# Second cross attention of a two-layer decoder: the output projection inside the attention's stage

**Profiler page.** How to read it: one execution, slowest core, us unless ns; L and a number is a source line. 1 busy time by engine, 2 the same in 40 slices (tenths; PEclk the granted TensorE clock), 3 DMA queues, 4 the chain that set the end, 5 groups by cost and what they waited for, 6 DMA issues and landing times. The chain is left out here.

```text
span 2477.7 us, 47145 instructions
## 1 busy us (share of the span) xinstructions
PE 2231.0 (90%) x16750; PEld 1759.6 (71%) x16756; DVE 1593.3 (64%) x2669; ACT 1186.3 (48%) x2264; POOL 1029.2 (42%) x707
## 2 busy tenths in 40 slices
PE   5699999999997799988998999999999998888866
PEld 2677777777774688866777688888888876666644
DVE  5367777777777333335423688888888884566663
ACT  2355656565653233322313666676666663233242
POOL 5168888888885000000100354455455451111320
PEclk8699999999996999989999999999999999899989
DMA  3000000001000221103303100000000001211200
GB/s 115 5 23 28 28 28 2 28 28 48 2 2 2 82 68 58 61 19 83 88 5 125 31 18 11 28 28 14 16 28 26 2 1 68 60 46 38 90 1 17
DMA packets 106424, 89.86 MB, mean 36 GB/s; under 512 B 33104, under 2 KB 86624, under 8 KB 106224
## 3 DMA queue, kind: packets, MB, share of 16 engines
q1 hardware_dynamic: 105936, 87.21, 11.6%
q0 software_dynamic: 288, 0.00, 0.0%
HBM read 86.15 MB, written 1.05 MB: 35 GB/s over the span
## 5 line engine op out<-in xcount | busy, mean ns | idle before, releaser
L2377 POOL TENSOR_TENSOR xT<-xT,x1b_ring 128x512 f32<-128x512 f32 (+1 forms) x176 | 248.2, 1410 | 212.6 <-ACT x1b_ring L2507 205.6
L1013 POOL TENSOR_TENSOR x0b_krstd<-x0b_krstd,minus_half 128x24 f32<-128x24 f32 x64 | 266.9, 4170 | 89.4 <-DVE x0b_krstd L1076 85.8
L1033 POOL TENSOR_TENSOR xT<-xT,x0b_ring 128x512 f32<-128x512 f32 (+1 forms) x170 | 239.7, 1410 | 40.2 <-ACT x0b_ring L1250 25.7
L111 DVE TENSOR_TENSOR x1b_plo<-x1b_ring,x1b_phi 128x512 fp32r<-128x512 f32 (+1 forms) x208 | 222.7, 1071 | 5.2 <-issue 4.9
L2522 ACT ACTIVATE x1b_ring<-x_ps,x1b_keymask 128x512 f32<-128x512 f32 (+1 forms) x208 | 142.9, 687 | 130.1 <-DVE xT L2449 125.0
L1250 ACT ACTIVATE x0b_ring<-x0b_ring 128x512 f32<-128x512 f32 (+1 forms) x208 | 131.2, 631 | 149.9 <-DVE x0b_ring L1094 141.7
L1126 DVE TENSOR_TENSOR x0b_ring<-x_ps,x0b_krstd 128x512 f32<-128x512 f32 (+1 forms) x208 | 142.9, 687 | 75.0 <-PE x_ps L918 73.9
L116 PE MATMUL x_ps<-x1b_qy,x1b_yT 128*128 128x512 f32 (+1 forms) x416 | 175.2, 421 | 4.3 <-ACT x1b_ring L2522 2.9
L2449 DVE SCALAR_TENSOR_TENSOR xT<-x_ps,x1b_keymask,xT 128x512 f32<-128x512 f32 (+1 forms) x176 | 131.2, 746 | 57.4 <-PE x_ps L118 56.4
L116 PE MATMUL x_ps<-x1b_phi,x1b_yv 128*128 128x512 f32 (+1 forms) x416 | 165.8, 399 | 1.5 <-ACT x1b_out_sb L2489 1.5
L118 PE MATMUL x_ps<-x1b_qy,x1b_yT 128*128 128x512 f32 (+1 forms) x416 | 163.8, 394 | 0.0
(11 more groups left out here) (596 smaller groups left out, 5660.2 us busy)
## 6 DMA issues: line engine op xcount, KB each, us to landing
x_y<-in_ctx_dram SPq DMA_DIRECT2D x8, 1536.0 KB
x_y<-in_ctx_dram SPq DMA_DIRECT2D x24, 512.0 KB, 3.8
a_wn<-in_L_attn_W_Q_dram SPq DMA_DIRECT2D x16, 256.0 KB, 3.0
a_wn<-in_L_attn_W_K_dram SPq DMA_DIRECT2D x16, 256.0 KB, 3.5
a_wn<-in_L_attn_W_V_dram SPq DMA_DIRECT2D x16, 256.0 KB, 4.0
a_won<-in_L_attn_W_O_dram SPq DMA_DIRECT2D x16, 256.0 KB, 2.9
x1a_wq<-in_L_xattn_Wq_dram SPq DMA_DIRECT2D x8, 512.0 KB, 8.9
x1c_wo<-in_L_xattn_Wo_dram SPq DMA_DIRECT2D x8, 512.0 KB, 7.1
```

The source lines that it names most:

```text
L111: return v.tensor_tensor(lo, exact, hi.bitcast(F32), ALU.subtract)
L1013: ins = g_.tensor_tensor(r, r, c.minus_half[:, 0:8].unsqueeze(1).broadcast_to([P, whole, 8]), ALU.pow)
L1033: g_.tensor_tensor(total[half][0:m, :], old, src, ALU.add).then_inc(summed, 1)
L2377: g_.tensor_tensor(total[half][0:m, :], old, src, ALU.add).then_inc(summed, 1)
```

**Starting point.**

| | us |
|---|---|
| median of 3 runs (lowest to highest) | 2482.18 (2479.97 to 2484.78) |
| time of the profiled execution | 2479.76 |
| its span | 2477.7 |
| TensorE busy in the span | 2231.0 (90%) |
| VectorE busy | 1593.3 (64%) |
| ScalarE busy | 1186.3 (48%) |
| GpSimd busy | 1029.2 (42%) |
| mean granted TensorE clock | 0.953 |

**Reference program.**

```python
q = (text_hidden @ Wq).reshape(B, T_text, N_HEADS, HEAD_DIM).transpose(0, 2, 1, 3)
k = (vision_tokens @ Wk).reshape(B, T_vis, N_KV_HEADS, HEAD_DIM).transpose(0, 2, 1, 3)
v = (vision_tokens @ Wv).reshape(B, T_vis, N_KV_HEADS, HEAD_DIM).transpose(0, 2, 1, 3)
...
scores = jnp.where(mask, jnp.einsum('bhtd,bhsd->bhts', q, k) / scale, -jnp.inf)
attn = jnp.nan_to_num(jax.nn.softmax(scores, axis=-1), nan=0.0)
out = jnp.einsum('bhts,bhsd->bhtd', attn, v)
out = out.transpose(0, 2, 1, 3).reshape(B, T_text, N_HEADS * HEAD_DIM)
return out @ Wo
```

**Modification.**

`x1_output` goes; its work moves to the end of `x1_attention`. The loads of Wo are issued once the last sequence's context has been used, into a ring of three buffers in `y`; the split pairs lie in the `qy` and `yT` buffers that the last scores leave. In the tail ScalarE makes the high parts of Wo pair 0 (step 27) and z pair 0 (step 36), GpSimd their low parts (steps 27 and 42), ScalarE and VectorE those of pair 1 (step 43). TensorE makes pair 0's part at step 45, one step before the last product with Wv, and pairs 1 to 7 after the steps. The four banks are 0, 1, 5 and 6.

```diff
--- before.py
+++ after.py
@@ -2040,6 +2040,10 @@
 
 
 QUADS1 = [(0, 4), (4, 4), (8, 4), (FULL, 1)]
+OUT_PAIR = 2
+OUT_BANKS = (0, 1, 5, 6)
+
+
 def cross_attention_1(nc, c, d):
 
 
@@ -2063,7 +2067,6 @@
 
         x1_queries(nc, c, d, ps, qz, wkT, mask8, load_context, mask_loaded)
         x1_attention(nc, c, d, ps, qz, wkT, y, mask8, load_context, y_loaded, mask_loaded)
-        x1_output(nc, c, d, ps, qz)
 
 
 def x1_queries(nc, c, d, ps, qz, wkT, mask8, load_context, mask_loaded):
@@ -2164,6 +2167,7 @@
 
 
 
+
     with Stage(nc, "x1b") as st:
         LIFE, LAG_SUB, LAG_HI, LAG_LO, LAG_PV = 17, 14, 15, 16, 17
         SLOTS = LIFE + 1
@@ -2185,6 +2189,13 @@
         total = [c.xT[:, 2 + f, :] for f in range(2)]
         mask_rows = ring[:, 0, 0:P]
 
+
+        pair = lambda ap: ap.rearrange("p (h n) -> p h n", h=OUT_PAIR)
+        tiles = OUT_PAIR * D // DKV
+        wo = [pair(y[:, tiles * i:tiles * (i + 1), :].rearrange("p t n -> p (t n)")) for i in range(3)]
+        w2 = [[pair(a[:, 0, 0:OUT_PAIR * D]) for a in both] for both in (qy, yT)]
+        z2 = [[pair(a[:, 1, 0:OUT_PAIR * B * S]) for a in both] for both in (qy, yT)]
+
         S_BANK, O_BANK, M_BANK, YQ_BANK, X_BANK = 0, 2, 4, 5, 7
         size = lambda kt: P if kt < FULL else TAIL1
         four = lambda ap: ap.rearrange("p (t n) -> p t n", t=4)
@@ -2195,6 +2206,8 @@
         AHEAD = {14: ("Q", 0, 0), 16: ("Q", 0, 1), 19: ("Y", 0, 0), 20: ("Y", 0, 1), 21: ("Y", 1, 0), 22: ("Y", 1, 1)}
         PIECES = len(HERE) + len(AHEAD)
         SPLIT_FROM = 5
+
+        W_AT, Z_AT, NEXT_AT = TILES + 1, TILES + 10, TILES + 17
 
         def piece_at(part, n):
 
@@ -2225,6 +2238,11 @@
         max_spread = st.sem("max_spread")
         sum_flipped, rowsum_done = st.sem("sum_flipped"), st.sem("rowsum_done")
         sum_spread, out_kept = st.sem("sum_spread"), st.sem("out_kept")
+        wo_loaded = [st.sem(f"wo_loaded{i}") for i in range(H1 // OUT_PAIR)]
+        w_hi, w_done, z_hi, z_done = st.sem("w_hi"), st.sem("w_done"), st.sem("z_hi"), st.sem("z_done")
+
+        w_first, z_first = st.sem("w_first"), st.sem("z_first")
+        used, projected = st.sem("used"), st.sem("projected")
         normed, out_full, out_done = st.sem("normed"), st.sem("out_full"), st.sem("out_done")
         apart = st.sem("apart")
 
@@ -2247,6 +2265,15 @@
                     for j in range(len(QUADS1)):
                         sp.wait_ge(yv_done, KT * b + (min(4 * j + 4, KT)))
                         load_context(sp, d["ctx_1024"][bass.ds(b + 1, 1)].rearrange("a k n -> (a k) n"), j)
+                sp.wait_ge(piece_done, PIECES * B)
+                sp.wait_ge(yv_done, KT * B)
+                for i in range(H1 // OUT_PAIR):
+                    if i == len(wo):
+                        sp.wait_ge(w_first, 1)
+                    elif i > len(wo):
+                        sp.wait_ge(w_done, i - len(wo))
+                    sp.dma_start(wo[i % len(wo)], d["L1_xattn_Wo"][i * OUT_PAIR * P:(i + 1) * OUT_PAIR * P, :]
+                                 .rearrange("(h p) n -> p h n", p=P)).then_inc(wo_loaded[i], 16)
 
             @block.tensor
             def _(pe):
@@ -2276,6 +2303,26 @@
                 pe.wait_ge(ready, 1)
                 for number, (kind, i, ch) in enumerate(AHEAD.values()):
                     make_piece(0, kind, i, ch, number)
+
+                def make_output(i):
+                    if i:
+                        pe.wait_ge(w_done, i)
+                        pe.wait_ge(z_done, i)
+                    else:
+                        pe.wait_ge(w_first, 1)
+                        pe.wait_ge(z_first, 1)
+
+                        pe.wait_ge(kept, TILES * B)
+                    last = i == H1 // OUT_PAIR - 1
+                    for t in range(T):
+                        for j in range(OUT_PAIR):
+                            mm = matmul3(pe, ps[:, OUT_BANKS[t], :], [a[:, j, t * P:(t + 1) * P] for a in z2[i % 2]],
+                                         [a[:, j, :] for a in w2[i % 2]], start=(i == 0 and j == 0),
+                                         stop=(last and j == OUT_PAIR - 1))
+                        if last:
+                            mm.then_inc(projected, 1)
+                    if not last:
+                        mm.then_inc(used, 1)
 
                 def step(part, seq, par, n):
                     f = half_at(part, n, 14)
@@ -2343,6 +2390,8 @@
                     if made:
                         ahead, (kind, i, ch), number = made
                         make_piece(seq + ahead, kind, i, ch, PIECES * seq + number)
+                    if part == "last" and n == TILES + 19:
+                        make_output(0)
                     f = half_at(part, n, 33)
                     if f is not None:
 
@@ -2357,6 +2406,8 @@
                         mm.then_inc(out_full, 1)
 
                 steps(pe, step)
+                for i in range(1, H1 // OUT_PAIR):
+                    make_output(i)
 
             @block.gpsimd
             def _(g_):
@@ -2381,6 +2432,13 @@
                         hi, lo = (a[0:m, kt, :] for a in yv)
                         g_.wait_ge(yv_hi, KT * seq + (kt + 1))
                         split(g_, hi, lo, y[0:m, kt, :]).then_inc(yv_done, 1)
+                    if part == "last" and n == W_AT:
+                        g_.wait_ge(w_hi, 1)
+                        split(g_, *w2[0], wo[0]).then_inc(w_first, 1)
+                    if part == "last" and n == TILES + 16:
+
+                        g_.wait_ge(z_hi, 1)
+                        split(g_, *z2[0], qz[:, 0:OUT_PAIR, :]).then_inc(z_first, 1)
 
                 steps(g_, step)
 
@@ -2460,8 +2518,21 @@
                         for ch in range(CC):
                             v.wait_ge(out_kept, 2 * (2 * seq + f) + (ch + 1))
                             v.tensor_tensor(py[:, ch, :], out_sb[:, ch, :], ps[:, X_BANK, :], ALU.mult).then_inc(normed, 1)
+                    if part == "last" and n == NEXT_AT:
+                        low_parts(1)
+
+                def low_parts(i):
+                    v.wait_ge(z_hi, i + 1)
+                    split(v, *z2[i % 2], qz[:, OUT_PAIR * i:OUT_PAIR * (i + 1), :]).then_inc(z_done, 1)
+                    v.wait_ge(w_hi, i + 1)
+                    split(v, *w2[i % 2], wo[i % len(wo)]).then_inc(w_done, 1)
 
                 steps(v, step)
+                for i in range(2, H1 // OUT_PAIR):
+                    low_parts(i)
+                for t in range(T):
+                    v.wait_ge(projected, t + 1)
+                    v.tensor_tensor(c.X[:, t, :], c.X[:, t, :], ps[:, OUT_BANKS[t], :], ALU.add)
 
             @block.scalar
             def _(act):
@@ -2469,6 +2540,13 @@
                     act.wait_ge(piece_full, number + 1)
                     act.activation(piece_parts(kind, i, ch)[0], ps[:, YQ_BANK + ch, 0:piece_width(kind, i)], ACT.Copy
                                    ).then_inc(piece_hi, 1)
+
+                def high_weights(i):
+                    act.wait_ge(wo_loaded[i], 16)
+                    act.activation(w2[i % 2][0], wo[i % len(wo)], ACT.Copy).then_inc(w_hi, 1)
+
+                def high_rows(i):
+                    act.activation(z2[i % 2][0], qz[:, OUT_PAIR * i:OUT_PAIR * (i + 1), :], ACT.Copy).then_inc(z_hi, 1)
 
                 def set_keymask(b):
                     act.activation(keymask[:, :], maskT[:, b], ACT.Copy).then_inc(keymask_set, 1)
@@ -2540,65 +2618,22 @@
                         heads = slice(8 * (f % 2), 8 * (f % 2) + 8)
                         act.activation(qz[:, heads, bass.ds((seq if f >= 0 else seq - 1) * S, S)],
                                        ps[:, X_BANK, :].rearrange("p (h s) -> p h s", s=S), ACT.Copy).then_inc(out_done, 1)
+                    if part == "last" and n == W_AT:
+                        high_weights(0)
+                    if part == "last" and n == Z_AT:
+
+                        act.wait_ge(out_done, 2 * B + 1)
+                        high_rows(0)
+                    if part == "last" and n == NEXT_AT:
+                        high_rows(1)
+                        high_weights(1)
 
                 steps(act, step)
-
-
-def x1_output(nc, c, d, ps, zT):
...
```

More of the change, by code:

```diff
@@ L2542, in step @@
                                        ps[:, X_BANK, :].rearrange("p (h s) -> p h s", s=S), ACT.Copy).then_inc(out_done, 1)
-                steps(act, step)
-def x1_output(nc, c, d, ps, zT):
[L2549 to L2599, removed]
@@ new lines, in step @@
+                    if part == "last" and n == W_AT:
[6 more added lines that the diff above has]
+                        high_weights(1)
+                steps(act, step)
+                act.wait_ge(out_done, 2 * B + 2)
+                for i in range(2, H1 // OUT_PAIR):
+                    act.wait_ge(used, i - 1)
+                    high_rows(i)
+                    high_weights(i)
```

**Outcome.** About level: a run takes 0.16% less time than it did.

| | before | after |
|---|---|---|
| median of 15 executions (lowest to highest), us | 2482.18 (2477.28 to 2488.32) | 2478.88 (2472.68 to 2482.81) |
| profiled execution, us | 2479.76 | 2474.88 |
| its span, us | 2477.7 | 2472.8 |
| mean granted TensorE clock of it | 0.953 | 0.953 |

The ratio of the times is 0.9984, with a 95% interval of 0.9976 to 0.9991: the kernel became faster by 4 us (2.2 to 6.0), not by 10.7. The time lies 1.4 us above the range. One execution of the kernel before, measured later, took 3172.5 us at a mean granted clock of 0.643; it is left out of every median, ratio and mean here.

A forecast was written before the change was run, and what follows sets the result against it. TensorE bounds the kernel where the change acts, apart from one gap; VectorE paces the attention's tail. Gains of 2.1, 7.1 and 2.8 us (12.0) less 1.3 charged give 10.7 us less, 2471.5 us; range 2467 to 2477.5 us.

The forecast's parts named there:

- 2.1 us and 7.1 us of TensorE's waits: Around the Wv product: 2.1 us for normalised values before it, 7.1 us for split z and Wo after; both go.
- 2.8 us of low clock: In the output projection: 14 matmuls each 0.2 us faster once the low clock is gone, 2.8 us gained.
- the slow matmuls of the projection: Projection matmuls up to 2075.49 us, before the change: one every 0.43 us at a clock of about 0.7, others every 0.227.
- charged 1.3 us: Attention's tail: 1.3 us lost to ScalarE's two added 1.05 us passes and a GpSimd split, as VectorE has no slack.
- one GpSimd split of 2.35 us: Attention's tail: GpSimd gets a split of 2.35 us, estimated from the same shape in the query stage.
- its way to a loss: 13 tail steps disturbed by 1 us each, low clock moved to another gap (2.8 us): 3.8 us loss, 2486 us; slower 0.04.

The follow-up runs named there:

- third trace: The changed kernel traced once more with no edit: 2473.56 us in one execution at a mean granted clock of 0.953, the stretch 94.8 us.

**Why the prediction was wrong.**

**The main cause, shown.** The kernel gained 4 us (2.2 to 6.0) and not 10.7, first of all because GpSimd's two splits of 128x1024 in the attention's tail held VectorE, which sets the tail's pace. This is the largest of three parts, as the sum below shows. VectorE's last split took 3.72 us instead of 1.37, and an operation on 128x4 elements 2.04 us instead of 0.16; the last attention matmul came 3.35 us later. With both splits left out it came 3.85 us earlier than in the changed kernel, and the whole kernel took 2470.6 us, where in the same comparison the changed kernel took 2474.8 us and the kernel before 2481.9 us (ratio to it 0.9952, 0.9937 to 0.9966, from four executions). With only the second split moved to VectorE it came 2.1 us earlier, and the whole kernel took 2471.7 us against 2482.1 us before in that comparison. In these traces the held operations read two SBUF operands, while VectorE's subtraction with one operand in PSUM stays at 0.68 us inside GpSimd's passes of 1.4 us, as here in the changed kernel:

```profile
2041.88 1.44 POOL L2428 TENSOR_TENSOR xT<-xT,x1b_ring 128x512 f32<-128x512 f32 x1 [0.28 <-ACT x1b_ring L2585]
...
2042.08 0.68 DVE L2476 TENSOR_TENSOR x1b_ring<-x1b_ring,x_ps 128x512 f32<-128x512 f32 x1
```

The Trainium skill, "Trainium Architecture — The Big Picture", section "What this means for kernel authors", calls what the two engines share an exclusive lock and not a split of bandwidth, and "GPSIMD Engine Reference", section "Specifications", names VectorE's instructions with two SBUF inputs among what contends; this case's trace agrees, with 3.72 us against 1.37.

**Removing the stage boundary: right in the waits, in part luck in the clock.** The prediction took off 2.1 us and 7.1 us of TensorE's waits and 2.8 us of low clock, 12.0 us. From the last attention matmul to the last addition to X it was 58.4 us and is 46.4 us in the first traces: 12.0 us less. In the mean of all traces it was 57.7 us and is 47.0 us, 10.8 us less, as the low clock varies. The prediction also put the slow matmuls of the projection, one every 0.43 us, at a granted clock of about 0.7. That was the mean of a longer stretch; where they ran, in the kernel before, the clock was 0.50:

```profile
2069.30:2075.40 6.10, 6.05 (x14) 4.79 (x15) 2.27 (x2) 0.63 (x1) 0.00 (x0) 0.50 1.05 390
```

The 2.8 us, worked out from the distances of the matmuls, do not depend on it.

**What the tail pays: the step that failed.** The prediction charged 1.3 us for ScalarE's two added passes and GpSimd's splits. It was 3.35 us in the first traces. The mechanism was named (VectorE shares the chain with both and is slower beside GpSimd), but its size was guessed, and one GpSimd split of 2.35 us was named where the change puts two into the tail (2.38 and 2.40 us). It could be read from the trace before: VectorE's split took 1.19 us beside GpSimd's passes of 1.4 us and 0.68 us alone, because it waited for the rest of a pass (it ended 0.55 us after it); beside passes of 2.4 us, in two places where nothing could be made up later, it waits for up to the whole pass. The charge was put on ScalarE's and GpSimd's passes together; with GpSimd's left out and ScalarE's kept, the last attention matmul came 0.5 us earlier than in the kernel before, so GpSimd's cost all of it.

**What the low clock gives back: taken as certain, but it varies.** The prediction took the 2.8 us of low clock away once and left the tail at full clock; that it moves to another gap stood only in its way to a loss. The stretch from a common event near the end of the attention to the last addition to X was 100.0 and 98.6 us in two traces before and 91.4, 91.4 and 94.8 us in three after. In the longest of the three the granted clock stood at 0.50 (the 1.2 GHz level) for 10.2 us, after TensorE had waited 1.67 and 1.89 us for operations of VectorE. The mean gain in the stretch is thus 99.3 - 92.5 = 6.8 us and not 8.6. Over all executions measured (60 before, 28 after, on several chips) the means are 2481.9 and 2477.1 us, 4.7 us apart with 1.5 us of uncertainty, and the mean granted clock is the same, 0.952 and 0.952 (from 45 and 28 of them), although the stretch has less low clock.

**The sum.** From the forecast 10.7 us to the 4.7 us of all executions 6.0 us are missing. In the mean of the traces the tail took 4.0 us more and not 1.3, which is 2.7 us (0.6 of them low clock in the third trace), what follows the tail gave 10.8 us and not 12.0, which is 1.2 us, and 2.1 us are open.

**What stays open.** From 6.8 to 4.7 us are 2.1 us, within the scatter of so few traces: the first layer's self attention, ahead of the change, took 276.2 to 280.5 us in code that didn't change. The five traced executions of the two kernels took 2479.8 and 2473.4 us in the mean, 6.5 us apart like the stretch, so the 2.1 us lie in executions that no trace shows. Ten of the 28 of the changed kernel had a mean clock of 0.950 or less and took 2481.0 us in the mean, and none of them was traced. Whether the low clock moves into the tail more often with the change isn't shown; with the work taken out of the tail it was low there too, for 3.4 us.

**The work put into the tail gained nothing measurable.** Wo loaded early and the projection in the same stage, with pair 0 made only after the product with Wv, took 2472.9 us (ratio 0.9960, 0.9946 to 0.9975), not above the changed kernel's 2474.8 us in the same comparison (0.9977, 0.9965 to 0.9990).

**What to carry to other kernels.**

A pass put on an idle GpSimd isn't free where VectorE sets the pace: charge the VectorE pass over two SBUF operands that meets it with a wait of up to GpSimd's whole pass, so keep GpSimd's passes short there, or give a single one to VectorE (1.2 us there, against 2.1 us lost). When a boundary goes, book its waits as the gain, and book the low clock behind it as a chance and not as a sum. A change worth 0.2% needs more traces than one for each kernel, as a stage that nobody touched moved by 4 us between two of them.

**What the runs showed of the hardware.**

An operation on 128x4 elements, usually 0.16 us, took 2.04 us while GpSimd ran 2.38 us. GpSimd waits as well, when VectorE is first: its 128x512 addition right behind that pass, begun 0.01 us after a VectorE split, took 1.83 us, while in the kernel before, begun 0.06 us ahead of the split, it took 1.29 us and the split 1.78 us. The granted clock fell to 0.50 after waits of TensorE of 1.67 and 1.89 us in one execution and didn't in two others of the same kernel; it fell after a wait of 1.49 us with nothing in the tail and didn't after 1.50 us in the kernel before; and it fell while TensorE waited 2.1 us ahead of the product with Wv. The same stage, with the same code, took 276.2 or 280.1 us.
